# Columns of z, context and h2 by transposing DMAs in place of TensorE, and an unrolled loop over items

## What was changed

Rows are now split into float16 high and low parts while they are still rows (ScalarE and VectorE write `row_parts`, 128 x 1024 elements, one buffer), and one transposing DMA on SyncE's queue writes both parts as columns. TensorE's `side_turn` goes; the matmuls that read the columns wait for `side_turned`. The columns of context are kept in the `h2` tiles. ScalarE splits a next job only when the transfer of the one before has landed. The jobs stay in their steps of `SIDE`; in the tail the split of the context's last tile follows group 0 of `project` and not group 1 (`TAIL_CTX`). The z rows of item 0 are still turned by TensorE. The loops over items of all engines are unrolled. Left out below: the twins of the unrolled loops, and `item_0_high` and `item_0_low`, which do for item 0 what `high_of` and `low_of` did.

```diff
...
@@ -57,7 +57,7 @@
 STEPS = NG + 3
 
 
-TAIL_CTX, TAIL_W, TAIL_ROWS, TAIL_H2 = 1, 3, 4, 7
+TAIL_CTX, TAIL_W, TAIL_ROWS, TAIL_H2 = 0, 3, 4, 7
...
@@ -107,10 +107,7 @@
     SIDE[LAST[_t] + 6].append(("ctx", _t))
 for _tile, _at in NORMS.items():
     SIDE[_at[2]].append(_tile)
-assert max(map(len, SIDE)) == 1 and not any(SIDE[s] for s in _W_STEPS)
-assert not any(SIDE[s] and SIDE[s + 1] for s in range(STEPS - 1))
-CTX_TURN = {t: s for s in range(STEPS) for kind, t in SIDE[s] if kind == "ctx"}
-W_START = {t: s for s, t in W_AT.items()}
+assert max(map(len, SIDE)) == 1 and not any(SIDE[s] and SIDE[s + 1] for s in range(STEPS - 1))
...
+def turned(i, job):
+
+
+    return 16 * (side(i, job) + 1 - TT)
...
-        z_hi, z_lo = sb("z_hi", [P, DK, T], F16), sb("z_lo", [P, DK, T], F16)
-        h2_hi, h2_lo = sb("h2_hi", [P, DK, T], F16), sb("h2_lo", [P, DK, T], F16)
+        z_all, h2_all = sb("z_all", [P, 2, DK, T], F16), sb("h2_all", [P, 2, DK, T], F16)
+        z_hi, z_lo, h2_hi, h2_lo = z_all[:, 0], z_all[:, 1], h2_all[:, 0], h2_all[:, 1]
...
-        ctx_hi, ctx_lo = sb("ctx_hi", [P, DK, P], F16), sb("ctx_lo", [P, DK, P], F16)
+        row_parts = sb("row_parts", [P, 2, C], F16)
...
+            def stack_parts(i, m, first=False):
+                if first:
+                    sp.wait_ge(low_split, (m + 1) * 2 * DK if m == 0 else SPLITS)
+                if first and m == 1:
+                    sp.wait_ge(bo_filled, 1)
+                sp.wait_ge(qkv_low, QKV * i + DK * (m + 1))
+                for part, kind in enumerate(((0, 0, 1), (0, 1, 0))[m]):
+                    for j in range(HPT):
+                        sp.dma_start(stacks[DH * part:DH * (part + 1), m, j],
+                                     qk_parts[DH * j:DH * (j + 1), m, kind]).then_inc(stacked, 16)
 
             def load_x(i, nxt, t):
 
                 before = side(i, ("z", t - 2)) if t >= 2 else side(i - 1, ("z", t + 2))
-                sp.wait_ge(side_filled, before + 1)
+                sp.wait_ge(side_low, before + 1)
                 sp.dma_start(xn[:, t % 2], x_rows[nxt, t]).then_inc(x_in[t % 2], 16)
 
             def store_out(f, t):
                 sp.wait_ge(out_ready, TT * f + t + 2)
                 sp.dma_start(out_rows[f, t], out_sb[:]).then_inc(stored, 16)
 
+            def side_turn(i, job):
+
+                kind, n = job
+                out = (z_all if kind == "z" else h2_all)[:].rearrange("p s k t -> p (s k) t")[:, :, n * P:(n + 1) * P]
+                sp.wait_ge(side_low, side(i, job) + 1)
+                sp.dma_start_transpose(out, row_parts[:].rearrange("p s c -> p (s c)")).then_inc(side_turned, 16)
+
+            def tail(i):
+
+                side_turn(i, ("ctx", TT - 1))
+                stack_parts(i, m=0)
+                stack_parts(i, m=1)
+                side_turn(i, ("h2", TT - 1))
+
+            def steps(i, nxt, first=False):
+
+                for s in range(STEPS):
+                    if s in F_EVAC and not first:
+                        rows_out(i, F_EVAC[s])
+                    for job in SIDE[s]:
+                        side_turn(i, job)
+                        if job in (("z", 0), ("z", 1)):
+                            load_x(i, nxt, job[1] + 2)
+                    if first and s in W2_LOAD:
+                        half = W2_LOAD[s]
+                        sp.wait_ge(biased, 3)
+                        sp.wait_ge(low_split, SPLITS + DK // 2 * (2 - half))
+                        rows = slice(FJ // 2 * half, FJ // 2 * (half + 1))
+                        sp.dma_start(w2_stage[:, rows], w2_rows[:, rows]).then_inc(w2_in[half], 16)
+
+            def rows_out(i, t):
+
+                store_out(i - 1, t)
+                sp.dma_start(base[:, t], x_rows[i, t]).then_inc(res_in[t % 2], 16)
+
             def iteration(i, nxt):
-                stack_parts(i)
+                tail(i)
                 load_x(i, nxt, 0)
                 load_x(i, nxt, 1)
-                for t in range(TT):
-                    store_out(i - 1, t)
-
-                    sp.dma_start(base[:, t], x_rows[i, t]).then_inc(res_in[t % 2], 16)
-                    if t < 2:
-                        load_x(i, nxt, t + 2)
+                steps(i, nxt)
+                rows_out(i, TT - 1)
 
             for tile, v in ((bet1, beta1), (gam1, gamma1)):
                 sp.dma_start(tile[:], column(v), allow_slow_non_contiguous=True).then_inc(cols_in, 16)
@@ -305,22 +340,19 @@
 
             sp.wait_ge(late_in, 16 * LATE)
             sp.dma_start(w1_stage[:, DK // 2:], w1_rows[:, DK // 2:]).then_inc(w1_in[1], 16)
-            stack_parts(0, True)
+            stack_parts(0, 0, True)
+            stack_parts(0, 1, True)
             for t in range(2):
                 sp.wait_ge(side_filled, t + 3)
                 sp.dma_start(xn[:, t], x_rows[1, t]).then_inc(x_in[t], 16)
             sp.wait_ge(stacked, 16 * STACK_DMAS)
             sp.dma_start(w1_stage[:, 0:DK // 2], w1_rows[:, 0:DK // 2]).then_inc(w1_in[0], 16)
-            load_x(0, 1, 2)
-            load_x(0, 1, 3)
-            sp.wait_ge(biased, 3)
-            for half in (1, 0):
-                sp.wait_ge(low_split, SPLITS + DK // 2 * (2 - half))
-                rows = slice(FJ // 2 * half, FJ // 2 * (half + 1))
-                sp.dma_start(w2_stage[:, rows], w2_rows[:, rows]).then_inc(w2_in[half], 16)
-            with sp.Fori(1, B - 1) as i:
+            steps(0, 1, True)
+            for i in range(1, B - 1):
                 iteration(i, i + 1)
             iteration(B - 1, B - 1)
...
-            def high(i, job):
-
-                act.wait_ge(side_filled, side(i, job) + 1)
-                high_of(*job, trans_ps[0] if job[1] == TT - 1 and job[0] != "z" else side_ps)
+            def high(i, job, first=False):
+
+                kind, n = job
+                if kind == "ctx":
+                    act.wait_ge(ctx_ready, 2 * (TT * (i - (n == TT - 1)) + n + 1))
+                    rows = ctx_rows[:]
+                elif kind == "z":
+                    act.wait_ge(z_ready, TT * (i + 1) + n + 1)
+                    rows = xn[:, n % 2]
+                else:
+                    act.wait_ge(h2_ready, TT * (i - (n == TT - 1)) + n + 1)
+                    rows = x1[:]
+                if first and job == ("z", 0):
+                    act.wait_ge(side_low, TT)
+                else:
+                    act.wait_ge(side_turned, turned(i, job) - 16)
+                act.activation(row_parts[:, 0], rows, ACT.Copy).then_inc(side_high, 1)
...
-            def context_copy(i, qt, half):
+                    item_0_high(t, trans_ps[t % 2])
+
+            def context_copy(i, qt, half, first):
 
                 n = 2 * (TT * i + qt) + half + 1
+                if half == 0 and (qt or not first):
+                    act.wait_ge(side_low, side(i, ("ctx", qt - 1 if qt else TT - 1)) + 1)
...
-            with act.Fori(1, B) as i:
+            for i in range(1, B):
...
-            def side_turn(i, job, ps):
-                kind, n = job
-                if kind == "ctx":
-                    pe.wait_ge(ctx_ready, 2 * (TT * (i - (n == TT - 1)) + n + 1))
-                    rows = ctx_rows[:]
-                elif kind == "z":
-                    pe.wait_ge(z_ready, TT * (i + 1) + n + 1)
-                    rows = xn[:, n % 2]
-                else:
-                    pe.wait_ge(h2_ready, TT * (i - (n == TT - 1)) + n + 1)
-                    rows = x1[:]
-                turn(ps, [rows[:, k * P:(k + 1) * P] for k in range(DK)], side_filled)
-
             def tail_step(i, j):
 
-                if j == TAIL_CTX:
+                if j == TAIL_W:
                     pe.wait_ge(p_low, NG * i)
-                    side_turn(i, ("ctx", TT - 1), trans_ps[0])
-                if j == TAIL_W:
                     for n in range(W_MMS):
                         output(i - 1, TT - 1, n, trans_ps[1])
-                if j == TAIL_H2:
-                    side_turn(i, ("h2", TT - 1), trans_ps[0])
 
             def project(i, first):
 
-                pe.wait_ge(side_low, TT if first else side(i - 1, ("h2", TT - 2)) + 1)
+                if first:
+                    pe.wait_ge(side_low, TT)
+                else:
+                    pe.wait_ge(side_turned, turned(i - 1, ("h2", TT - 2)))
...
-                pe.wait_ge(side_low, side(f + 1, ("h2", TT - 1)) + 1)
+                pe.wait_ge(side_turned, turned(f + 1, ("h2", TT - 1)))
...
-            def output(i, t, n, ps):
+            def output(i, t, n, ps, first=False):
 
                 if n == 0:
-
-                    pe.wait_ge(side_low, side(i + (t == TT - 1), ("ctx", t)) + 1 + (
-                        sum(map(len, SIDE[CTX_TURN[t] + 1:W_START[t]])) if t < TT - 1 else 0))
+                    pe.wait_ge(side_turned, turned(i + (t == TT - 1), ("ctx", t)))
+                    if t == 0:
+                        pe.wait_ge(qkv_low if first else gelu_done, QKV if first else FJ * i)
+                    elif t < TT - 1:
```

(68 more changed lines are left out.)

## The computation

```python
h = layernorm(x, gamma1, beta1)
Q, K, V = heads(h @ Wq + bq), heads(h @ Wk + bk), heads(h @ Wv + bv)
scores = where(causal, einsum('bhqd,bhkd->bhqk', Q, K) / sqrt(32), -inf)
ctx = merge(einsum('bhqk,bhkd->bhqd', softmax(scores), V))
x1 = x + ctx @ Wo + bo
h2 = layernorm(x1, gamma2, beta2)
x2 = x1 + gelu(h2 @ W1 + b1, approximate=False) @ W2 + b2
return x + gate[:, None, None] * (x2 - x)
```

## The kernel as it stood

| | before |
|---|---|
| median of 3 runs | 3004.9 us (2999.63 to 3005.72) |
| the profiled execution, from first to last instruction | 3000.1 us |
| TensorE busy (matmul) | 2839.3 us (95%) |
| VectorE busy | 1852.0 us (62%) |
| ScalarE busy | 1579.1 us (53%) |
| chain that ended last | TensorE 85%, ScalarE 6%, VectorE 4%, issue 4% |
| mean granted TensorE clock | 0.974 |

### Profiler output for the unedited kernel

One profiled execution on the slowest core, in us unless ns is written; L12 is line 12 of the kernel. 1 busy time (PEld: TensorE's weight loads), 2 busy tenths in 40 slices (PEclk: granted clock), 3 DMA queues, 4 the chain that ended last, 5 costly groups with the idle time before them and its releaser, 6 DMA issues.

```text
span 3000.1 us, 56687 instructions
## 1 busy us (share of the span) xinstructions
PE 2839.3 (95%) x19966; PEld 1618.1 (54%) x19966; DVE 1852.0 (62%) x3506; ACT 1579.1 (53%) x3619; POOL 544.1 (18%) x1816
## 2 busy tenths in 40 slices
PE   7779999999999999999999999999999999999989
PEld 5544646555464555646555464555646455464544
DVE  3674837567484665838567484765838566484762
ACT  3774727455383654727455373645627355373641
POOL 0220302112031120302112030220302112030220
PEclk9879999999999999999999999999999999999999
DMA  4301020200202011020200202011020200202000
GB/s 127 101 25 45 30 58 22 56 20 27 50 29 58 16 42 31 30 58 22 65 12 27 50 30 58 22 37 29 30 57 22 65 12 27 50 30 58 22 15 15
DMA packets 57334, 118.44 MB, mean 39 GB/s; under 512 B 15249, under 2 KB 15249, under 8 KB 56465
## 3 DMA queue, kind: packets, MB, share of 16 engines
q1 hardware_dynamic: 51296, 112.24, 13.6%
q10 hardware_dynamic: 5680, 1.60, 0.3%
HBM read 46.69 MB, written 16.78 MB: 21 GB/s over the span
## 4 chain that ended last, share of the span: by engine, by line
PE 85%; ACT 6%; DVE 4%; issue 4%; ACTq 1%; POOL 0%; DVEq 0%; POOLq 0%
PE dense L661 21%; PE dense L675 18%; PE dense L634 18%; PE trans L580 9%; PE dense L688 4%; PE score L708 4%; ACT probs L469 4%; PE value L730 3%; PE dense L580 2%; PE trans L688 1%; PE trans L661 1%; PE score L713 1%; DVE pt_lo L855 1%; PE value L733 1%; DVE rmax L935 1%
## 5 line engine op out<-in xcount | busy, mean ns | idle before, releaser
L469 ACT ACTIVATE probs<-score,nmax,exp_scale 128x512 f32<-128x512 f32 (+3 forms) x1024 | 631.6, 629 | 169.0 <-POOL nmax L371 166.7
L675 PE MATMUL dense<-w_hi,g_all 128*128 128x512 f16 x2048 | 668.4, 379 | 2.5 <-DVE out_sb L966 2.5
L935 DVE TENSOR_REDUCE rmax<-score 128x1 f32<-128x384 f32 (+3 forms) x704 | 450.2, 640 | 190.3 <-PE score L713 180.5
L855 DVE TENSOR_TENSOR pt_lo<-trans,pt_hi 128x512 f16<-128x512 f32 (+1 forms) x704 | 445.7, 633 | 6.5 <-ACT pt_hi L423 6.5
L368 POOL TENSOR_TENSOR umax<-log_p,rmax 128x1 f32<-128x1 f32 (+2 forms) x704 | 138.3, 196 | 1715.8 <-DVE rmax L935 1715.7
L423 ACT ACTIVATE pt_hi<-trans 128x512 f16<-128x512 f32 (+1 forms) x704 | 398.3, 566 | 87.3 <-PE trans L580 79.8
L580 PE MATMUL trans<-ident,probs 128*128 128x128 f32 x2560 | 409.6, 279 | 29.6 <-DVE pt_lo L855 25.6
L457 ACT ACTIVATE probs<-dense,b,inv_s 128x512 f32<-128x512 f32 x240 | 186.8, 778 | 427.9 <-PE dense L661 427.9
L675 PE MATMUL dense<-w_lo,g_all 128*128 128x512 f16 x1024 | 388.0, 379 | 0.0
L661 PE MATMUL dense<-h_hi,w_hi 128*128 128x512 f16 x960 | 364.8, 380 | 1.4 <-DVE h_lo L844 1.4
L661 PE MATMUL dense<-h_lo,w_hi 128*128 128x512 f16 x960 | 364.8, 380 | 0.0
(11 more groups left out here) (172 smaller groups left out, 4533.5 us busy)
## 6 DMA issues: line engine op xcount, KB each, us to landing
stacks<-g_all SPq DMA_DIRECT2D x384, 128.0 KB, 2.4
xn<-in_x SPq DMA_DIRECT2D x64, 256.0 KB, 2.8
out<-out_sb SPq DMA_DIRECT2D x64, 256.0 KB, 2.0
base<-in_x SPq DMA_DIRECT2D x60, 256.0 KB, 2.8
g_all<-in_L_cond_W SPq DMA_DIRECT2D x4, 2048.0 KB, 9.0
base<-in_x ACTq DMA_DIRECT2D x2, 512.0 KB, 5.1
stacks<-in_L_cond_Wq SPq DMA_DIRECT2D x1, 1024.0 KB, 8.0
stacks<-in_L_cond_Wk SPq DMA_DIRECT2D x1, 1024.0 KB, 10.5
```

The source lines that it names most:

```text
L469: e = act.activation(probs[:, g % 2, a * width:(a + 1) * width], score_ps[g % 2][:, a * width:(a + 1) * width], ACT.Exp, bias=nmax[:, g % ...
L675: mm = pe.matmul(ff_ps[:], gsrc[:, j, t * P:(t + 1) * P], wsrc[:, j], start=(n == 0), stop=(n == F_MMS - 1))
L855: dve.tensor_tensor(pt_lo[:, g % 3, 0:width], trans_ps[g % 2][:, 0:width], pt_hi[:, g % 3, 0:width], ALU.subtract).then_inc(p_low, 1)
L935: dve.tensor_reduce(rmax[:, g % 2, 0:heads], ps, AX_X, ALU.max).then_inc(maxed, 1)
```

## A guess before measuring

The prediction took TensorE to set the time: 3005 us, less 194 us for removed transposes and unrolled loops, plus 240 us of waits for turns by DMA, made 3051 us. It predicted 3050 us, between 2890 and 3300 us.

## Timing with the edit

| | before | after |
|---|---|---|
| median of four runs | 3004.97 us (2999.63 to 3005.72) | 3084.0 us (3078.57 to 3085.23) |
| the profiled execution | 3000.1 us | 3076.7 us |
| TensorE busy (matmul) | 2839.3 us (95%) | 2799.8 us (91%) |
| mean granted TensorE clock | 0.974 | 0.960 |

What follows compares the result with a forecast made beforehand.

Steps and rivals of the forecast that it cites:

- gains of 194 us: Whole kernel: 81 us from transposes taken off TensorE plus 113 us from unrolling the loops.
- new waits of 240 us: Latency of turns by DMA: 15.5 us lost an item, at Wo, behind ScalarE and at the tail, in sixteen items.
- TensorE sets the time: Whole kernel: 85% of the chain of waits is TensorE's own work, issued without gaps in mid-item.
- a removed job of four transposes: On TensorE: each job holds it 0.43 us; twelve go an item, about 188 in all, 81 us nearly all gained.
- Each loop edge costs 7.5 us: Each pass round the loop: 2.22 + 2.62 us of issue, then slow matmuls; 15 edges, 113 us back by unrolling.
- A turn of 256 KB lands in 5 us: Transposing DMA: estimated from a plain transfer's 2.8 us by a guessed factor of 1.8; break-even at 4.2 us.
- with about 3 us the time would be 2907 us: Strongest opposite case: a turn lands like a plain transfer, an item loses only 6 us; no separate chance given.
- a rival of 10.5 us: Transposing DMA: eight 128x128 blocks of 1309 ns run serially, giving some 3500 us for the kernel; chance 0.1.
- TensorE waits 4.5 + 4.5 + 1 us an item at Wo: Matmuls with Wo from steps 11 and 35: TensorE waits for almost the whole context transfer, twice an item.
- 3 + 2 us an item: Second z and first h2 tile, two steps behind another turn: ScalarE waits for the one row buffer's landing.
- 0.5 us at the tail: Tail of each item: 0.5 us lost to the latency of a turn.

## Review

### Why the prediction was right

The forecast was 3050 us, slower, by gains of 194 us against new waits of 240 us. The measured time is 3084 us. **The main cause of the slowdown is that TensorE waits for turns to land at places where the order of work has nothing else for it: 129 us at the product with Wo and 45 us ahead of the hidden layer, together 174 of the 177 us that turning by DMA costs; unrolling hides 99 us of that.** The direction and the two halves were right (turning by DMA was to cost 240 - 81 = 159 us and cost 177; unrolling was to give 113 us and gave 99), but that the number came so close is in part luck, as errors within the 159 us cancel. Point by point:

- *TensorE sets the time, and a removed job of four transposes is worth 0.43 us, 81 us in all.* The price is right: steps without a wait became 0.44 us shorter, and 768 transposes, 192 jobs and not 188, are gone. The sum is not to be seen. With the waits at Wo and ahead of the hidden layer taken away, the kernel took 2901.9 us, the kernel that is only unrolled 2901.5 us. The trace finds the gain given back in three places. The first item is 15.5 us longer; its granted clock stays at 0.50 for 27 us where it was 0.99. The last attention and its tail are 6.2 us longer; TensorE waits 6.4 and 9.8 us for the last two turns. In attention TensorE waits longer for ScalarE's probabilities and VectorE's low parts of them, 50 us more in the whole kernel, the largest part of it in step 5, behind ScalarE's wait for the one row buffer. That these are the causes is read from traces and was not isolated by a run.
- *Each loop edge costs 7.5 us, and unrolling gives back 113 us.* Unrolling alone gave 99 us, 6.6 us an edge. The two gaps of 2.22 and 2.62 us, 65.6 us over all edges, are gone and the clock behind them stays up: half-clock time fell from 158 to 76 us. The Trainium skill, "Runtime: NRT & Kernel Launch", section "Instruction fetch mechanics", says that a taken branch breaks the sequential prefetch of instructions, which is one reason to unroll. The traces agree in that the gaps stand only where the loop turns, and that the two instruction queues on the profile's page count 358 packets with the loop and 238 without, eight more an edge; which of them a gap waited for they don't show.
- *A turn of 256 KB lands in 5 us.* Too long: 3.1 us, hardly more than a plain transfer of the same size (2.8 to 3.0 us). The prediction had said that with about 3 us the time would be 2907 us. That it was slower all the same comes from what was left out ahead of the transfer and behind it. The Trainium skill, "Advanced Engine Details and Errata", section "X-Bar Transpose (TRN2)", says that such DMAs are as fast as regular ones; this case agrees. The Trainium skill's 1309 ns for one 128x128 block by DMA ("VectorE: DVE Perf Modes", "The three transpose paths"), eight of which the prediction laid end to end for a rival of 10.5 us, does not add up so: eight blocks went in one transfer of 3.1 us.
- *TensorE waits 4.5 + 4.5 + 1 us an item at Wo.* Measured 4.5, 3.6 and 0 us, 8.1 an item; with other columns in place of the turned ones 129 us came back, 8.1 an item. The size was nearly right by errors that cancel. The landing was taken 1.9 us too long. Against that, two things were left out. The transfer started later than assumed: at step 11 the row parts were ready at 1246.4 us, because VectorE reaches the low part only behind a maximum and a probability tile of the next step, and of the 3.46 us of the transfer 3.35 were idle time, where the forecast hid 0.5. And the clock fell behind the wait: idle time at Wo is 90.7 us, 5.7 an item, and the rest of the 8.1 goes with work at half clock; the time at half clock in the whole kernel fell from 247 to 148 us with the other columns. In the one later item whose clock stayed up behind step 11 the step was longer by 3.4 us; in the others the clock was granted at half for a while, and the median is 4.5 us.
- *ScalarE waits behind the row buffer, 3 + 2 us an item.* It waits 46.5 us in all, 2.9 us an item, and TensorE's steps behind it, 5 and 20, are 1.3 and 0.5 us longer. So the term was more than twice too large. A second row buffer was not tried.
- *0.5 us at the tail.* This term was mis-sized: 2.8 us an item. The turn waits not for its data but for SyncE, which is issuing 12 plain transfers (7.5 us). With the turn put ahead of them the kernel took 3033.6 us, 45 us less.
- *Item 0 like all others.* It was longer by 21.3 us, and the prediction had no term for it. With both waits taken away 16 us of that stay (225.6 us for 209.5), by the trace above all the clock's.

So the step that was weak is the latency: it was priced as one transfer's length, and what counts is the time from the last row result to the first matmul that needs the columns. That holds the place of the VectorE operation in its order (it starts some 2 us after ScalarE's), SyncE's queue (up to 7 us) and the landing (3.1 us), and behind the wait the half clock.

### What to carry to other kernels

A job moved from a busy TensorE to DMA can pay only where the matmul that reads its result comes later than the whole path: the producer's place in its own order, the issuing queue's backlog, and the landing. Count that path against the steps that lie between, and give each urgent transfer a place ahead of bulk issues on its queue. Even that is not enough by itself: here, with the waits away, 768 transposes less on TensorE gave nothing (2901.9 us for 2901.5); by the traces longer waits for ScalarE and VectorE and the clock of the first item took it back. Price two changes that come together apart: here unrolling was worth 99 us and hid more than half of what the turns by DMA cost.

### What the runs showed of the hardware

- A transposing DMA of 128 x 1024 float16 elements holds SyncE's queue for 1.23 us, where a plain issue takes some 0.3 to 0.6 us, and lands 3.1 us after its issue. The queue's packets rose from 51296 to 254048, about 1056 for each of the 192 turns; the stack transfers still landed in 2.3 us (2.4 before).
- A hardware loop's edge showed 4.8 us without TensorE work in one iteration of 179 us, and half clock behind it.
- Behind the idle stretch of 2.9 to 3.9 us at step 11 of the changed kernel the granted clock fell to one half (1.2 GHz) in 14 of the 15 items after the first, for 3.4 us in most and for 6.8 us in three, and in one it stayed up. In item 0 it stood at 0.51 from 104 to 131 us in the changed kernel and at 0.50 with both waits taken away, and at 1.00 before and 0.99 with the loops unrolled alone; why it didn't come back while TensorE was 97% busy (26.23 of 27 us) was not settled.
